# Graph layer with attention and feed-forward: both feature halves aggregated per count tile, second projection half kept in act_t, phi(Q) in two groups

**Profiler page.** One profiled execution on the slowest core, in us unless ns is written; L12 is line 12 of the kernel. 1 busy time (PEld: TensorE's weight loads), 2 busy tenths in 40 slices (PEclk: granted clock), 3 DMA queues, 4 the chain that ended last, 5 costly groups with the idle time before them and its releaser, 6 DMA issues.

```text
span 1104.8 us, 13217 instructions
## 1 busy us (share of the span) xinstructions
PE 1010.4 (91%) x4932; PEld 845.4 (77%) x4932; DVE 569.9 (52%) x1030; ACT 301.7 (27%) x556; POOL 165.6 (15%) x209
## 2 busy tenths in 40 slices
PE   4769999999999989989789997779999997999998
PEld 3557887887888979968667866556777896999886
DVE  4766677778754867762355127741166410123254
ACT  5465213223224232231222123311023310125300
POOL 8011001001002040040300010000240006037100
PEclk9989999999999989999989999998999998999999
DMA  8121213112002021122244026642363202012043
GB/s 304 39 72 30 54 38 85 33 29 90 14 26 77 24 96 51 47 62 85 91 162 149 0 72 210 209 149 77 117 185 110 74 1 67 10 29 67 1 171 144
DMA packets 49405, 92.58 MB, mean 84 GB/s; under 512 B 16676, under 2 KB 20112, under 8 KB 49320
## 3 DMA queue, kind: packets, MB, share of 16 engines
q1 hardware_dynamic: 41640, 66.32, 18.2%
q0 software_dynamic: 7680, 25.17, 7.4%
HBM read 67.22 MB, written 23.76 MB: 82 GB/s over the span
## 4 chain that ended last, share of the span: by engine, by line
PE 68%; DVE 11%; DMA 7%; POOL 6%; ACT 4%; issue 4%; SPq 1%; POOLq 0%; DVEq 0%; ACTq 0%
PE PS L1249 8%; PE PS L1357 8%; PE PS L1251 8%; PE PS L1250 8%; PE PS L1358 8%; PE PS L1359 8%; POOL ring L374 4%; PE PS L1288 3%; PE PS L1434 2%; PE PS L1433 2%; PE PS L1432 2%; DMA ctu<-ct_d 2%; DMA x_d<-xh 2%; PE PS L1485 2%; PE PS L1486 2%
## 5 line engine op out<-in xcount | busy, mean ns | idle before, releaser
L1249 PE MATMUL PS<-ring,act_t 128*128 128x512 f32 (+1 forms) x480 | 195.8, 408 | 4.0 <-POOL ring L374 4.0
L1251 PE MATMUL PS<-ring,act_t 128*128 128x512 f32 (+1 forms) x480 | 191.7, 399 | 0.0
L1250 PE MATMUL PS<-ring,act_t 128*128 128x512 f32 (+1 forms) x480 | 190.9, 398 | 0.0
L1357 PE MATMUL PS<-act_t,ring 128*128 128x416 f32 (+1 forms) x432 | 162.8, 377 | 14.1 <-POOL ring L374 11.5
L1358 PE MATMUL PS<-act_t,ring 128*128 128x416 f32 (+1 forms) x432 | 154.3, 357 | 0.0
L1359 PE MATMUL PS<-act_t,ring 128*128 128x416 f32 (+1 forms) x432 | 153.8, 356 | 0.0
L1249 PEld LDWEIGHTS PS<-ring,act_t 128*128 128x128 f32 (+1 forms) x480 | 90.5, 188 | 27.3 <-POOL ring L374 6.1
L1251 PEld LDWEIGHTS PS<-ring,act_t 128*128 128x128 f32 (+1 forms) x480 | 89.8, 187 | 22.7
L1250 PEld LDWEIGHTS PS<-ring,act_t 128*128 128x128 f32 (+1 forms) x480 | 90.2, 188 | 21.7 <-issue 0.7
L1412 PE MATMUL PS<-hs,cf 128*128 128x512 f32 (+1 forms) x200 | 82.3, 411 | 24.9 <-ACT cf L742 23.3
L1357 PEld LDWEIGHTS PS<-act_t,ring 128*128 128x128 f32 x432 | 83.0, 192 | 22.3 <-POOL ring L374 14.9
(11 more groups left out here) (172 smaller groups left out, 1616.4 us busy)
## 6 DMA issues: line engine op xcount, KB each, us to landing
stage<-in_wslices_dram POOLq DMA_DIRECT2D x60, 256.0 KB, 3.1
stage_x<-in_wslices_dram POOLq DMA_DIRECT2D x36, 256.0 KB, 3.1
xr<-x_d SPq DMA_DIRECT2D x27, 256.0 KB, 3.1
ctu<-ct_d SPq DMA_DIRECT2D x20, 320.0 KB, 3.4
phin_d<-phiq SPq DMA_DIRECT2D x8, 625.0 KB, 3.2
xrow<-in_x_dram SPq DMA_DIRECT2D x9, 512.0 KB, 3.6
xh<-in_x_dram SPq DMA_DIRECT2D x18, 256.0 KB, 2.6
x_d<-xh SPq DMA_DIRECT2D x18, 256.0 KB, 3.3
```

The costliest lines, as they stand in the source:

```text
L1249: pe.matmul(out_ap, node_rows(0, k, t), ring[:, slot(k0 + k), 0, :], start=(k == 0), stop=False)
L1250: pe.matmul(out_ap, node_rows(1, k, t), ring[:, slot(k0 + k), 0, :], start=False, stop=False)
L1251: ins = pe.matmul(out_ap, node_rows(0, k, t), ring[:, slot(k0 + k), 1, :], start=False, stop=(k == KD - 1))
L1357: pe.matmul(out_ap, w[0], x_t[:, 0, k, o:o + n], start=(k == 0), stop=False)
```

**Starting point.**

| what | value |
|---|---|
| time, median of 3 runs | 1105.84 us (1103.92 to 1105.92) |
| profiled execution | 1107.0 us, span of the trace 1104.8 us |
| TensorE matmul busy | 1010.4 us (91% of the span) |
| VectorE busy | 569.9 us (52%) |
| ScalarE busy | 301.7 us (27%) |
| GpSimd busy | 165.6 us (15%) |
| granted TensorE clock, mean | 0.972 |

**Task.**

```python
xn = layernorm(x)                                   # x: 1250 x 1024
h = xn @ W                                          # graph convolution
agg = segment_sum(h[src] * (dinv[src] * dinv[dst])[:, None], dst, 1250)
gnn = relu(agg + b)
phiQ, phiK = elu_plus_one(Q), elu_plus_one(K)       # linear attention, 16 heads of 64
context = (phiQ @ S) / (phiQ @ Z + 1e-6)            # S = phiK^T V, Z = sum of phiK
mix = context @ Wo.T + bo
x = x + gnn + mix
x = x + ffn(layernorm(x))                           # four gated / plain layers
```

**Modification.** The order of TensorE's units becomes: h of half 0, h of half 1, m of half 0, then for each count tile agg of half 0 and agg of half 1, then m of half 1, then all of mix. A count tile is loaded and cast once, by GpSimd's queue where it was SyncE's. The projection's second half lies in the columns of `act_t` that its own node tile has just spent (features 4 to 7), and for the last two tiles in two slots of the weight ring; the ring's slots are numbered anew from M0 on. phi(Q) is brought back in two groups: features 0 to 3 (12 pieces) during the aggregation, and 4 to 7 after it, column chunk by column chunk, with mix waiting for the chunk that it needs. The bias `bo` leaves the aggregation's output step and is added to the reloaded sum (`mix_bias`) ahead of each mix tile's output.

```diff
+PIECES = [(f + 4 * g, c) for g in range(2) for c in range(3) for f in range(4)]
+EARLY_PIECES = 12
+
+
+def pieces_of(t):
+
+    return range(2 * t, 2 * t + 2) if 2 * t < EARLY_PIECES else range(0)
+
+
+def pieces_before(t):
+
+    return EARLY_PIECES + 4 * (1 + sum(t * P + rows(t) > CHUNKS[c][0] for c in (1, 2)))
...
-    u += [("agg", 0, t) for t in range(NT)]
     u += [("h", 1, t) for t in range(NT)]
     u += [("m", 0, p) for p in range(KD)]
-    u += [("agg", 1, t) for t in range(NT)]
-    u += [("mix", 0, t) for t in range(2)]
+    u += [("agg", half, t) for t in range(NT) for half in range(2)]
     u += [("m", 1, p) for p in range(KD)]
-    u += [("mix", 0, t) for t in range(2, NT)]
+    u += [("mix", 0, t) for t in range(NT)]
...
+            if k in (A0 - RING, A0 - RING + 1):
+                wait_full(eng, UNIT["agg", 1, NT - 1])
+            elif k in SLAB_END:
                 wait_full(eng, SLAB_END[k])
             else:
                 eng.wait_ge(w_used, k + 1 - sum(e < k for e in SLAB_END))
 
         def slot(k):
-            return k % RING
+            return k % RING if k < M0 else (k - KD) % RING
+
+        def hs1(hl, t):
+
+            if t < NT - 2:
+                return act_t[0:rows(t), hl, 4:8, t * P:t * P + P]
+            return ring[0:rows(t), 4 + t - (NT - 2), hl, :].rearrange("p (a b) -> p a b", a=4)
+
+        def as_rows(ap, half):
+            return ap.rearrange("p (a b) -> p a b", a=4) if half else ap
+
+        def h_rows(half, hl, t):
+            return hs1(hl, t) if half else hs[0:rows(t), hl, t, :]
...
-            def ctu_load(i):
+            def xh_load(i):
+                t, half = divmod(i, 2)
                 if i >= 2:
-                    sp.wait_ge(clo_ready, i - 1)
-                sp.dma_start(ctu[:, i % 2].rearrange("p a b -> p (a b)"), ct_d[i % NT]).then_inc(ctu_in[i % 2], 16)
-
-            def xh_load(i):
-                half, t = divmod(i, NT)
-                if i >= 2:
-                    sp.wait_ge(x1_stored[i % 2], 16 * (i // 2))
-                sp.dma_start(xh[0:rows(t), i % 2, :],
-                             x[t * P:t * P + rows(t), half * 512:half * 512 + 512]).then_inc(xh_in[i % 2], 16)
-
-            def gb_load(half):
-                if half:
-                    sp.wait_ge(x1_ready, NT)
-                cols = slice(half * 512, half * 512 + 512)
-                sp.dma_start(gb_sb[:, 0, :], gb[:, cols].to_broadcast([P, 512])).then_inc(gb_in, 16)
-                sp.dma_start(gb_sb[:, 1, :], bo[:, cols].to_broadcast([P, 512])).then_inc(gb_in, 16)
+                    sp.wait_ge(x1_stored[half], 16 * t)
+                sp.dma_start(xh[0:rows(t), half, :],
+                             x[t * P:t * P + rows(t), half * 512:half * 512 + 512]).then_inc(xh_in[half], 16)
...
             for p in range(WO_BUFS):
                 wo_load(p)
+            for j in range(PH_BUFS):
+                ph_load(j)
+            for p in range(WO_BUFS, KD):
+                wo_load(p)
             for i in range(2 * NT):
-                half, t = divmod(i, NT)
-                if i == NT:
-                    gb_load(1)
-                    for p in range(WO_BUFS, KD + WO_BUFS):
+                t, half = divmod(i, 2)
+                if half == 0:
+                    for j in pieces_of(t):
+                        ph_load(j + PH_BUFS)
+                if i == 1:
+                    for p in range(KD, KD + WO_BUFS):
                         wo_load(p)
-                    for j in range(PH_BUFS):
-                        ph_load(j)
-                if i + 2 < 2 * NT:
-                    ctu_load(i + 2)
-                if i >= NT:
-                    for j in range(3 * (t + 1), min(3 * (t + 1) + 3, 3 * KD)):
-                        ph_load(j)
                 sp.wait_ge(x1_ready, i + 1)
                 sp.dma_start(x1_d[t * P:t * P + rows(t), half * 512:half * 512 + 512],
-                             xh[0:rows(t), i % 2, :]).then_inc(x1_stored[i % 2], 16)
+                             xh[0:rows(t), half, :]).then_inc(x1_stored[half], 16)
                 if i + 2 < 2 * NT:
                     xh_load(i + 2)
+            for p in range(4):
+                ph_load(EARLY_PIECES + PH_BUFS + p)
+                wo_load(KD + WO_BUFS + p)
 
             for b in range(2):
                 sp.wait_ge(x1_stored[b], 16 * NT)
-            sp.dma_start(w3s_sb[:], w3s.to_broadcast([P, D])).then_inc(w3s_in, 16)
+            sp.dma_start(bo_sb[:], bo.to_broadcast([P, D])).then_inc(gb_in, 16)
...
+            for j in range(EARLY_PIECES + PH_BUFS + 4, 3 * KD):
+                ph_load(j)
...
-            for n in range(42, len(slices)):
+            for n in range(42, HI_ACT - 6):
+                weights(n)
+
+            def ctu_load(t):
+                if t >= 2:
+                    pool.wait_ge(clo_ready, t - 1)
+                pool.dma_start(ctu[:, t % 2].rearrange("p a b -> p (a b)"), ct_d[t]).then_inc(ctu_in[t % 2], 16)
+
+            for b in range(PHI_BUFS):
+                pool.wait_ge(phin_stored[b], 16 * len(range(b, KD, PHI_BUFS)))
+            for b in range(2):
+                pool.wait_ge(ct_stored[b], 16 * NT // 2)
+            for t in range(2):
+                ctu_load(t)
+            for n in range(HI_ACT - 6, HI_ACT):
+                weights(n)
+            for t in range(2, NT):
+                ctu_load(t)
+            for n in range(HI_ACT, len(slices)):
...
-                if half:
-                    wait_full(act, UNIT["agg", 0, NT - 1])
-                nc.scalar.activation(hs[0:rows(t), 0, t, :], PS[0:rows(t), bank(u), :], ACT.Copy,
+                nc.scalar.activation(h_rows(half, 0, t), as_rows(PS[0:rows(t), bank(u), :], half), ACT.Copy,
                                      scale=dinv[0:rows(t), t:t + 1]).then_inc(hs_hi, 1)
 
-            def cf_out(i):
-                act.wait_ge(ctu_in[i % 2], 16 * (i // 2 + 1))
-                if i >= 2:
-                    wait_full(act, UNIT["agg", (i - 2) // NT, (i - 2) % NT])
-                nc.scalar.activation(cf[:, i % 2], ctu[:, i % 2], ACT.Copy).then_inc(cf_ready, 1)
+            def cf_out(t):
+                act.wait_ge(ctu_in[t % 2], 16 * (t // 2 + 1))
+                if t >= 2:
+                    wait_full(act, UNIT["agg", 1, t - 2])
+                nc.scalar.activation(cf[:, t % 2], ctu[:, t % 2], ACT.Copy).then_inc(cf_ready, 1)
...
-                if t in (6, 8):
-                    cf_out((t - 6) // 2)
-            for t in range(NT - 1):
-                cf_out(t + 2)
             for t in range(NT):
                 h_out(1, t)
-                if t == 2:
-                    cf_out(NT + 1)
+                if t in (4, 6):
+                    cf_out((t - 4) // 2)
...
             for t in range(NT):
-                for i in range(3 * t, min(3 * t + 3, 3 * KD)):
+                for i in pieces_of(t):
                     ph_split(i)
                 if t + 2 < NT:
-                    cf_out(NT + t + 2)
+                    cf_out(t + 2)
             wait_full(act, UNIT["agg", 1, NT - 1])
             for p in range(KD):
+                if p < 4:
+                    ph_split(EARLY_PIECES + p)
                 m_out(1, p)
+            for i in range(EARLY_PIECES + 4, 3 * KD):
+                ph_split(i)
...
+                a = xh[0:r, half, :]
+                dve.scalar_tensor_tensor(gt[0:r, :], PS[0:r, bank(u), :], dinv[0:r, t:t + 1], gb_sb[0:r, half, :],
                                          ALU.mult, ALU.add).then_inc(acc_free[bank(u)], 1)
                 wait_read(dve, u)
-                link(dve.scalar_tensor_tensor(a, gt[0:r, :], 0.0, a, ALU.max, ALU.add))
-                dve.tensor_tensor(a, a, gb_sb[0:r, 1, :], ALU.add).then_inc(x1_ready, 1)
+                dve.scalar_tensor_tensor(a, gt[0:r, :], 0.0, a, ALU.max, ALU.add).then_inc(x1_ready, 1)
+                dve.wait_ge(x1_ready, i + 1)
...
             for t in range(NT):
-                for i in range(3 * t, min(3 * t + 3, 3 * KD)):
-                    f, c = divmod(i, 3)
-                    o, n = CHUNKS[c]
-                    dve.wait_ge(ph_hi, i + 1)
-                    dve.tensor_tensor(act_t[:, 1, f, o:o + n], ph_in[:, i % PH_BUFS, 0:n],
-                                      act_t[:, 0, f, o:o + n].bitcast(F32), ALU.subtract).then_inc(ph_lo, 1)
-                agg_out(NT + t)
+                for i in pieces_of(t):
+                    ph_rest(i)
+                agg_out(2 * t)
+                agg_out(2 * t + 1)
                 if t + 1 < NT:
-                    c_lo(NT + t + 1)
-
+                    c_lo(t + 1)
+            for p in range(KD):
+                if p < 4:
+                    ph_rest(EARLY_PIECES + p)
+                m_lo(1, p)
+
+            def mix_bias(i):
+
+                half, t = divmod(i, NT)
+                r = rows(t)
+                dve.wait_ge(gb_in, 32)
+                dve.wait_ge(xr_in[i], 32 if half else 16)
```

(125 more changed lines are left out.)

3 lines of the change are left out of this document (removed).

**Forecast.** The prediction took TensorE, waiting for count tiles, to set the aggregations' pace. It summed 29 us there, 4 from the m units, less 2 of charges, to 31 us or somewhat more: 1074 us, between 1064 and 1084.

**After the run.** Faster: a run takes 2.6% less time than it did.

The changed kernel takes 1076.46 us (median of four runs, 1075.84 to 1077.5) where the kernel before takes 1104.88 us; the ratio is 0.9744, interval 0.9727 to 0.9761. The span of the profiled execution goes from 1104.8 to 1074.8 us, 30.0 us less.

The account below looks back on a forecast made before the run.

Parts of the forecast that it names:

- two reasons: Aggregations: a count tile serves 40 matmuls (9.3 us) instead of 20, and its load stands in another queue; load and cast should hide.
- 3 to 4 us back from the m units: M units of half 1: they keep part of their 5.8 us wait for Wo and give 3 to 4 us back.
- 1 us was charged for the weights of the second projection: Second projection: its weights are split straight behind the first, with no aggregation to hide them; a loss of 1 us.
- About 1 us was charged for SyncE: SyncE's queue: two stores waited for in each 9.3 us, just its limit, cushioned by three banks; a loss of about 1 us.
- The added bias step: Bias step on VectorE: claimed to be off the path, with no charge in the sum.
- The main term: Both aggregations: waits for count tiles cost 12.2 and 17.0 us, 29 in all, most of it counted as gained.
- The way to slower that did not come: Second half's moving operand, four separate blocks: streams at half speed, adds 46 us, time 1120 us; slower overall had 0.03.

**Why the prediction was right, but for the m units.**

**The main cause.** The change is faster because the aggregations no longer wait for count tiles: the two took 122.65 us before and 92.72 us after, 29.9 us less, where the whole span fell by 30.0 us. TensorE's waits for the cast of a count tile went from 23.3 us to none. The rest is slower matmuls: in or right behind waits of 6.6, 2.6 and 1.9 us the granted clock stood at 0.50 (1.2 GHz) for three stretches of the aggregations, some 13 us in all, and it is 1.00 (2.4 GHz) throughout now; TensorE was busy there for 99.4 us before and 92.7 us after. The prediction counted 29 us here, by setting the matmuls at the pace of the projection beside them, 0.231 us each; after the change they take 0.232 us.

**What in the change did it.** The prediction gave two reasons, that a tile now serves 40 matmuls and that its load stands in another queue. The second was not needed. With the new order and the loads put back into SyncE's queue the kernel took 1077.2 us, the same as with them in GpSimd's, 1076.46 us. With the old order and only the queue changed it took 1093.4 us and its aggregations 111.3 us, a good third of the gain. A tile every 4.6 us was too often because of what stood ahead of each load: in the first aggregation, SyncE's waits for stores and, at the start, weight slices; in the second, the waits for stores and three pieces of phi(Q) per tile, behind which VectorE came late to the split that frees a count tile's buffer. With the loads in GpSimd's queue and the reload of phi(Q) left out the old order's second aggregation took 46.4 us, which is TensorE's own pace. So the old order was not too fast for the chain of one tile as such; it was too fast for that chain with stores or phi(Q) in between. The new order doubles the time per tile, spreads 12 phi pieces over the aggregation's first six tiles where 24 stood in the second aggregation, and takes the bias step out of VectorE's output step there. Which of these three would have been enough was not taken apart.

**The step that missed: 3 to 4 us back from the m units.** The m units are eight small products (S times a slice of Wo) behind the aggregations; each needs its slice loaded, and there are four buffers. Those of half 1 kept part of their wait for Wo, as forecast (5.8 us before, 2.9 us after), but the stage gave nothing back: 15.6 us before, 15.7 us after. The prediction looked only at the loads of Wo. It overlooked that the ring's slots had been numbered anew, so that GpSimd's casts and splits of the next layer's first two weight slices start in just this stage, where before GpSimd did nothing. During them VectorE's steps with two operands in SBUF took 1.78, 1.35 and 1.05 us instead of 0.69, 0.59 and 0.58 us, and SyncE issued the late loads of Wo later, since each stood behind a phi piece that waited for VectorE. With GpSimd's splits held until the m units were done, and nothing else changed, the stage took 12.9 us, 2.8 us less: the missing gain, nearly to its size. Of this 2.3 us are the steps of VectorE, by which the second late load of Wo is issued earlier; 0.6 us are a shorter transfer of that load (4.65 us instead of 5.22 us), perhaps because two loads of weight slices were held along with the splits. The Trainium skill states the rule in "SBUF — State Buffer", section "Who interferes with whom": a VectorE instruction with two SBUF inputs contends with a GpSimd instruction that reads SBUF, and the second to start waits for the first. The trace agrees in two of the three steps: the one of 1.78 us began at 695.86 us, just behind GpSimd's split that began at 695.83 us and took 1.27 us, and ended half a microsecond after it, and the one of 1.05 us likewise ended 0.4 us after the second split. The step of 1.35 us began at 697.68 us, 0.3 us ahead of GpSimd's second cast, and was slow all the same, which the order of starts does not explain. VectorE's steps with one operand in PSUM kept their 0.75 and 0.68 us beside GpSimd.

**The charges.** 1 us was charged for the weights of the second projection, which are now split straight behind the first; TensorE waited 1.5 us for them. About 1 us was charged for SyncE, which waits for two stores in each pair of units; it waited 57.4 us in all for 18 stores, 3.2 us each instead of the 4.42 us the estimate took, and TensorE waited for none of it. The added bias step was set at nothing, as off the path. It costs about 1 us: in the second half of mix TensorE waits for the layer norm that follows VectorE's output step 3.3 us, where it waited 2.1 us before, and that stage takes 73.4 us instead of 72.4 us. TensorE waited 2.1 us there in both runs with the bias in the aggregation's output step and 3.0 to 3.2 us in the runs that had all of phi(Q) and the bias in mix.

**Where luck comes in.** The forecast was a gain of 31 us, and the span fell by 30.0 us, but not term by term. The m units' 3 to 4 us did not come and the bias step cost 1 us; against that, SyncE's charge of 1 us was not due, the aggregations gave 29.9 us instead of 29, and two waits vanished that the prediction did not name: 1.7 us for the projection's last scaled tile ahead of the first aggregation (now the other half of the projection lies between), which makes up for the new wait for weights, and most of 1.7 us for Wo in the m units of half 0, a stage that fell from 9.1 to 8.1 us. The main term was right by its mechanism; that the sum is so close is in part luck.

**The way to slower that did not come.** The second half's moving operand lies in four separate blocks of 128 columns in the activations. Its matmuls took 394 and 397 ns in the median, those from the contiguous tile beside them 389 ns, and from one start to the next a matmul took 0.23 us with either (units of 20 took 4.58 to 4.68 us).

**What stays open.** The first aggregation of the old order with nothing ahead of its loads kept 2.8 us of waits and took 51.5 us; steps of VectorE of about 2 us beside GpSimd's splits stand ahead of its longest wait, but no run moved these splits. Why the m stage still takes over 12 us was followed as far as the wait for the last loads of Wo (3.4 us with GpSimd's splits held) behind four buffers; more buffers were not tried.

**What to carry to other kernels.**

Where an operand is fetched and converted for each short piece of work, first do all the work that one fetch can serve: with twice the matmuls per tile, and half of phi(Q) moved out of the way, the chain of load, cast and split left the critical path, and it did not matter any more which queue did the loading. The Trainium skill says in "DMA: Bandwidth & Descriptors", section "Issuing engines are not separate DMA queues", that issuing from several engines only saves the sequencer's time to initiate the transfer. The transfers here agree with it: a count tile landed in 3.4 us in the median from SyncE's queue and 3.5 us from GpSimd's in the old order, in 3.7 and 4.0 us in the new one. Still the move alone took 11 us from the aggregations of the old order, because a load also waits for everything that its engine's program waits for ahead of it. And when buffers are renumbered, ask which engine is released earlier by that, and whom it then runs beside: with two splits of weights (and the loads behind them) held until the m units were done, that stage was 2.8 us shorter, and the kernel took 1073.12 us where it took 1076.46 us without that.

**What the runs showed of the hardware.**

VectorE's steps with two operands in SBUF took up to 2.6 times as long beside GpSimd's casts and splits (1.78 us where 0.69 us is usual), those with an operand in PSUM did not change (0.75 and 0.68 us). Short waits of TensorE came with a lower clock: in the m units of the changed kernel the first six passes took 2.74 us at a granted clock of 1.00 (2.4 GHz); behind three waits of 2.1, 2.2 and 0.65 us six passes took 4.76 us, and from 700.1 to 710.2 us the granted clock was 0.50 (1.2 GHz).
